# Semaphores' first values set by five engines, and a third gate buffer and a directly loaded first scale in the feed-forward stage

### What is the reference?

```python
def act_qdq(x):
    qmax = 2.0 ** (ACT_BITS - 1) - 1.0
    scale = jnp.maximum(jnp.max(jnp.abs(x)) / qmax, 1e-12)
    return jnp.clip(jnp.round(x / scale), -qmax - 1.0, qmax) * scale
...
x = act_qdq(x)
up = act_qdq(x @ lpbq_dequant(w_up).T)
gate = act_qdq(x @ lpbq_dequant(w_gate).T)
sig = fixed_qdq_u16(jax.nn.sigmoid(gate))
gate = act_qdq(gate * sig)
o = act_qdq(gate * up)
return o @ lpbq_dequant(w_down).T
```

### What was edited?

Three parts. First, in every stage the semaphores' first values are set by five engines in turn instead of GpSimd alone. Second, the loop of the gate chunks uses the input buffer `x`, which is free by then, as a third chunk buffer: the load of chunk i + 3 waits for the product of chunk i, and three loads are issued at the loop's start. Third, the attention stage reduces its maxima to one column, stores 128 values, and the feed-forward stage loads all 128 into every partition, so that one reduction along the row on VectorE gives the first scale, without GpSimd's reduction across partitions.

```diff
@@ -42,8 +42,10 @@
     def start(self):
 
 
-        for sem in self.sems:
-            self.nc.gpsimd.sem_inc(sem, 1 + self.free.get(sem.name, 0))
+        nc = self.nc
+        engines = [nc.gpsimd, nc.vector, nc.scalar, nc.tensor, nc.sync]
+        for i, sem in enumerate(self.sems):
+            engines[i % len(engines)].sem_inc(sem, 1 + self.free.get(sem.name, 0))
         self.nc.all_engine_barrier()
 
     def close(self):
@@ -826,8 +828,8 @@
                     for u in range(NU):
                         sp.wait_ge(x2ok, 1 + m * NU + u + 1)
                         sp.dma_start(x2r[m // PB, m % PB * NU + u], x2[:, u]).then_inc(stored, 16)
-            sp.wait_ge(amo, 1 + NB * NU)
-            sp.dma_start(amax_d, am[:]).then_inc(out, 16)
+            sp.wait_ge(amf, 2)
+            sp.dma_start(amax_d, am1[:]).then_inc(out, 16)
             sp.wait_ge(out, 17)
             sp.wait_ge(stored, 1 + NB * NU * 16)
 
@@ -1002,6 +1004,8 @@
                     for u in range(NU):
                         dve.wait_ge(x2ok, 1 + d * NU + u + 1)
                         nc.vector.tensor_reduce(am[:, d * NU + u:d * NU + u + 1], x2[:, u], AX.X, ALU.max, apply_absolute_value=True).then_inc(amo, 1)
+            dve.wait_ge(amo, 1 + NB * NU)
+            nc.vector.tensor_reduce(am1[:], am[:], AX.X, ALU.max).then_inc(amf, 1)
 
 
 Q16 = 32767.0
@@ -1026,6 +1030,9 @@
     def dve_part(self, nc, dve, maxima, unit=None):
         if maxima is not None:
             self.dve_column(nc, dve, maxima)
+        self.dve_chain(nc, dve, unit)
+
+    def dve_chain(self, nc, dve, unit=None):
         dve.wait_ge(self.red, 2)
         nc.vector.tensor_scalar(self.t[:], self.r[:], 1.0 if unit is None else unit, 1.0 / Q16, ALU.mult, ALU.mult).then_inc(self.chain, 1)
         dve.wait_ge(self.chain, 2)
@@ -1135,6 +1142,10 @@
 
             return v.bitcast(I16)[:, 0:CW_]
 
+        def chain(i):
+
+            return x[:].rearrange("p a d -> p (a d)") if i % 3 == 2 else g[:, i % 3]
+
         def gate_at(m):
             if held(m):
                 return z[:, chained(m) % NZ]
@@ -1142,7 +1153,7 @@
 
         @block.sync
         def _(sp):
-            sp.dma_start(amx[:], amx_d).then_inc(aml, 16)
+            sp.dma_start(amx[:], amx_d.rearrange("p o -> o p").partition_broadcast(P)).then_inc(aml, 16)
             sp.dma_start(x[:], xr[0]).then_inc(xin, 16)
             sp.dma_start(idn[:], ident).then_inc(idl, 16)
 
@@ -1157,7 +1168,7 @@
                 sp.dma_start(dst[h * P:(h + 1) * P, n * TB:(n + 1) * TB], o[:, t % NO]).then_inc(st[t % NO], 16)
 
             def load_gate(i):
-                sp.dma_start(g[:, i % 2], gate_v[i // CPH, i % CPH]).then_inc(gin[i % 2], 16)
+                sp.dma_start(chain(i), gate_v[i // CPH, i % CPH]).then_inc(gin[i % 3], 16)
 
             def store_g2(i):
                 sp.wait_ge(gm, 1 + i + 1)
@@ -1178,6 +1189,8 @@
                 sp.wait_ge(st[r], 1 + NG // NO * 16)
             load_gate(0)
             load_gate(1)
+            sp.wait_ge(trd, 1 + NB * KD)
+            load_gate(2)
             def load_g2(m):
                 h, c = source(m)
                 sp.dma_start(gate_at(m), g2_v[h, c]).then_inc(cgi[buf(m)], 16)
@@ -1224,8 +1237,8 @@
                 store_tile(t[0])
                 store_tile(t[1])
                 sp.wait_ge(pr, 1 + i + 1)
-                if i + 2 < NT_:
-                    load_gate(i + 2)
+                if i + 3 < NT_:
+                    load_gate(i + 3)
                 store_tile(t[2])
                 store_g2(i)
                 for j in t[3:]:
@@ -1271,7 +1284,6 @@
         def _(pool):
             nc.gpsimd.memset(magic[:], -MAGIC).then_inc(mset, 1)
             nc.gpsimd.memset(eps[:], EPS).then_inc(mset, 1)
-            xs.pool_part(nc, pool)
             gs.pool_part(nc, pool)
             for i in range(NT_):
                 pool.wait_ge(sg, 1 + i + 1)
@@ -1362,12 +1374,12 @@
 
             def less_magic(i):
                 act.wait_ge(a1, 1 + i + 1)
-                nc.scalar.activation(g[:, i % 2], g[:, i % 2], ACT.Identity, bias=magic[:]).then_inc(a2, 1)
+                nc.scalar.activation(chain(i), chain(i), ACT.Identity, bias=magic[:]).then_inc(a2, 1)
 
             def sigmoid(i):
                 act.wait_ge(a2, 1 + i + 1)
                 act.wait_ge(gst[i % NZ], 1 + i // NZ * 16)
-                nc.scalar.activation(z[:, i % NZ], g[:, i % 2], ACT.Sigmoid, scale=gs.s).then_inc(sg, 1)
+                nc.scalar.activation(z[:, i % NZ], chain(i), ACT.Sigmoid, scale=gs.s).then_inc(sg, 1)
 
             copy_xt(0)
             act.wait_ge(xs.ok, 2)
@@ -1441,8 +1453,8 @@
                 nc.vector.tensor_reduce(am[:, t % NG:t % NG + 1], o[:, t % NO], AX.X, ALU.max, apply_absolute_value=True).then_inc(mxd, 1)
 
             def round_gate(i):
-                dve.wait_ge(gin[i % 2], 1 + (i // 2 + 1) * 16)
-                nc.vector.tensor_scalar(g[:, i % 2], g[:, i % 2], gs.mul, MAGIC, ALU.mult, ALU.add).then_inc(a1, 1)
+                dve.wait_ge(gin[i % 3], 1 + (i // 3 + 1) * 16)
+                nc.vector.tensor_scalar(chain(i), chain(i), gs.mul, MAGIC, ALU.mult, ALU.add).then_inc(a1, 1)
 
             def round_sigmoid(i):
                 dve.wait_ge(b1, 1 + i + 1)
@@ -1450,14 +1462,15 @@
 
             def times_gate(i):
                 dve.wait_ge(b2, 1 + i + 1)
-                nc.vector.tensor_tensor(z[:, i % NZ], z[:, i % NZ], g[:, i % 2], ALU.mult).then_inc(pr, 1)
+                nc.vector.tensor_tensor(z[:, i % NZ], z[:, i % NZ], chain(i), ALU.mult).then_inc(pr, 1)
 
             def largest_g2(i):
                 dve.wait_ge(pr, 1 + i + 1)
                 nc.vector.tensor_reduce(am2[:, i:i + 1], z[:, i % NZ], AX.X, ALU.max, apply_absolute_value=True).then_inc(gm, 1)
 
             dve.wait_ge(aml, 17)
-            xs.dve_part(nc, dve, amx[:])
+            nc.vector.tensor_reduce(xs.r[:], amx[:], AX.X, ALU.max).then_inc(xs.red, 1)
+            xs.dve_chain(nc, dve)
             dve.wait_ge(xs.ok, 2)
             round_x(0)
             for n in range(NB):
```

More of the change, by code:

```diff
@@ L765, in attn0_stage @@
         r2, x2 = s.sb("r2", [P, 2, NU, D]), s.sb("x2", [P, NU, D])
-        am = s.sb("am", [P, T // P])
+        am, am1 = s.sb("am", [P, T // P]), s.sb("am1", [P, 1])
         st, mv = s.sb("st", [P, 3, NU, 6]), s.sb("mv", [P, 3, NU, 2])
@@ L772, in attn0_stage @@
         pps = s.ps("pps", [P, NU, P])
-        cst, set_, out, stored = s.sem("cst"), s.sem("set"), s.sem("out"), s.sem("stored")
+        cst, set_, out, stored, amf = s.sem("cst"), s.sem("set"), s.sem("out"), s.sem("stored"), s.sem("amf")
         yin, xin = [s.sem("yin0"), s.sem("yin1")], [s.sem("xin0"), s.sem("xin1")]
@@ L1060, in ffn_stage @@
         unit = s.sb("unit", [P, 2])
-        amx = s.sb("amx", [P, T // P])
+        amx = s.sb("amx", [P, P])
         amg, amu = s.sb("amg", [P, NG]), s.sb("amu", [P, NG])
@@ L1082, in ffn_stage @@
         st = [s.sem(f"st{n}") for n in range(NO)]
-        gin = [s.sem(f"gin{n}") for n in range(2)]
+        gin = [s.sem(f"gin{n}") for n in range(3)]
         gst = [s.sem(f"gst{n}") for n in range(NZ)]
@@ L2883, in build @@
             ("xg", [D, TAU, CW]), ("yg", [D, TAU, CW]), ("hp", [D, 2 * TAU]),
-            ("x2", [T, D]), ("amx", [P, T // P]), ("x3", [T, D]), ("x4", [T, D]),
+            ("x2", [T, D]), ("amx", [P, 1]), ("x3", [T, D]), ("x4", [T, D]),
             ("u", [DI, T]), ("z", [DI, T]), ("dt", [DI, T]), ("w", [DI, T]), ("xd", [NX, T]), ("xt", [D, T]), ("y", [DI, T]))}
```

### Where does the old version spend its time?

How to read it: one execution, slowest core, us unless ns; L and a number is a source line. 1 busy time by engine, 2 the same in 40 slices (tenths; PEclk the granted TensorE clock), 3 DMA queues, 4 the chain that set the end, 5 groups by cost and what they waited for, 6 DMA issues and landing times. The chain is left out here.

```text
span 5233.4 us, 41832 instructions
## 1 busy us (share of the span) xinstructions
PE 4217.1 (81%) x13009; PEld 2169.7 (41%) x13009; DVE 3576.6 (68%) x3920; ACT 1888.3 (36%) x2715; POOL 2738.9 (52%) x1580
## 2 busy tenths in 40 slices
PE   8997967699999199788638778778777769978886
PEld 6776865344433044333213333333333323435553
DVE  4554447322466465378759999999999967745776
ACT  1111114222344711067724443344444434413342
POOL 4445954000122011058869999999999952222221
PEclk9998987699999599898769999999999889989999
DMA  3422232422466945334451151151151134530000
GB/s 103 116 82 60 81 110 89 151 97 89 171 242 236 373 177 193 131 138 180 154 195 51 62 193 47 65 182 59 65 185 56 63 120 169 192 123 9 33 33 32
DMA packets 366824, 641.76 MB, mean 123 GB/s; under 512 B 67814, under 2 KB 153479, under 8 KB 354450
## 3 DMA queue, kind: packets, MB, share of 16 engines
q1 hardware_dynamic: 329554, 596.16, 32.7%
q10 hardware_dynamic: 37056, 43.00, 2.3%
HBM read 410.90 MB, written 228.16 MB: 122 GB/s over the span
## 5 line engine op out<-in xcount | busy, mean ns | idle before, releaser
L2177 PE MATMUL sc_yp<-sc_Z,sc_idn 128*128 128x512 f32 x2048 | 1046.6, 655 | 422.6 <-ACT sc_yo L2141 167.5
L2101 POOL TENSOR_TENSOR sc_X<-sc_Bm,sc_w 128x1024 f32<-128x1024 f32 x512 | 1190.9, 2361 | 14.2 <-issue 14.2
L2177 PEld LDWEIGHTS sc_yp<-sc_Z,sc_idn 128*128 128x128 f32 x2048 | 413.4, 208 | 1024.0 <-issue 747.8
L2123 ACT ACTIVATE sc_A<-sc_dt,keep_A 128x1024 f32<-128x1024 f32 x512 | 572.0, 1117 | 502.7 <-DVE sc_Z L2213 398.5
L1317 PE MATMUL ff_ps<-ffn_R 128*128 128x512 f32 x1536 | 675.9, 602 | 24.8 <-ACT ff_o L1361 24.0
L1317 PEld LDWEIGHTS ff_ps<-ffn_R 128*128 128x128 f32 x1536 | 294.6, 193 | 400.6 <-issue 371.1
L2213 DVE TENSOR_TENSOR sc_Z<-sc_A,sc_Cm 128x1024 f32<-128x1024 f32 x352 | 431.0, 1225 | 19.2 <-issue 7.1
L2208 DVE TENSOR_TENSOR_SCAN sc_A<-sc_A,sc_X 128x1024 f32<-128x1024 f32 x176 | 401.4, 2281 | 16.4 <-POOL sc_X L2101 16.4
L2208 DVE TENSOR_TENSOR_SCAN sc_A<-sc_A,sc_hc,sc_X 128x1024 f32<-128x1024 f32 x176 | 412.2, 2342 | 0.0
L2107 POOL TENSOR_TENSOR sc_Z<-sc_H,sc_Cm 128x1024 f32<-128x1024 f32 x160 | 376.6, 2354 | 36.3 <-DVE sc_H L2208 35.8
L71 POOL TENSOR_TENSOR gp_pbd<-gp_r,gp_msk 128x512 f32<-128x512 f32 x144 | 182.2, 1265 | 236.7 <-DVE gp_r L472 236.7
(11 more groups left out here) (352 smaller groups left out, 7352.6 us busy)
## 6 DMA issues: line engine op xcount, KB each, us to landing
sc_Bm<-d_xd SPq DMA_DIRECT2D x64, 512.0 KB, 11.6
sc_Cm<-d_xd SPq DMA_DIRECT2D x64, 512.0 KB, 13.5
ffn_gate_d<-ff_o SPq DMA_DIRECT2D x96, 256.0 KB, 2.3
ff_g<-ffn_gate_d SPq DMA_DIRECT2D x24, 1024.0 KB, 6.0
ffn_up_d<-ff_o SPq DMA_DIRECT2D x96, 256.0 KB, 6.3
ffn_g_d<-ff_z SPq DMA_DIRECT2D x24, 1024.0 KB, 6.4
ffn_R<-ffn_g_d SPq DMA_DIRECT2D x8, 3072.0 KB, 10.9
ffn_R<-ffn_up_d SPq DMA_DIRECT2D x8, 3072.0 KB, 21.4
```

Source lines behind the costliest of these rows:

```text
L2101: nc.gpsimd.tensor_tensor(X[:, k % RX], Bm[:, n], w[:, j % 2], ALU.mult).then_inc(db, 1)
L2123: nc.scalar.activation(A[:, k % 2], dt[:, j % 2], ACT.Exp, scale=keepA[:, n:n + 1]).then_inc(ex, 1)
L2177: last = nc.tensor.matmul(yp[:, e * TB:(e + 1) * TB], idn[:], Z[:, k % RZ, e * TB:(e + 1) * TB], start=(n == 0), stop=(n == NS - 1))
```

### How fast was the old version?

| | before |
|---|---|
| median of three runs | 5240.44 us (5240.23 to 5250.07) |
| profiled execution, its time / its span | 5235.22 us / 5233.4 us |
| mean granted TensorE clock | 0.908 |
| busy: TensorE, VectorE, ScalarE, GpSimd | 4217.1, 3576.6, 1888.3, 2738.9 us |
| first gate chunk's load issued | at 1350.8 us |
| rounding of the first and of the last gate chunk starts | at 1356.1 and 1681.2 us |

### Faster or slower?

Change in run time: -1.0%.

The changed kernel takes 5187.33 us (median of four runs, 5185.49 to 5188.62) against 5240.33 us (four runs, 5236.71 to 5250.07) for the kernel before: a ratio of 0.9896, 95% interval 0.9881 to 0.9911, or 47 to 62 us less. The two profiled executions have spans of 5233.4 and 5185.4 us, 48.0 us apart. The forecast was 35 us; by the medians 18 us more than that were gained, by the spans 13 us more.

The account below looks back on a forecast made before the run. The prediction took TensorE's 24.0 us of idle time to cap the gate loop's gain. Its terms, 21 + 13 + 1.5 = 35 us off 5240, gave about 5205 us, with 5188 to 5224 us for eight in ten.

Parts of the forecast that it names:

- the mechanism: Gate loop: the third buffer starts the load about 14 us earlier, so VectorE's 61.8 us wait should go; TensorE sets the gain.
- the cap: Gate loop: TensorE's idle time, 24.0 us, all waiting for ScalarE's evictions, caps the gain; 21 us of it taken.
- the first wait: Gate loop: the wait before the loop is under way stays, so 21 us of the 24.0 us is taken.
- a better number: Gate loop: a TensorE tile takes 3.5 us; iterations with three tiles need 10.5 us but get about 14 us.
- the semaphores' first values: Eight stage starts: about 385 increments, about 21 us at one engine; five engines remove up to 17 us; 13 us taken.
- the first scale: Feed-forward start: without GpSimd's reduction (5.26 us wait) the chain ends earlier, but x must still land; 1.5 us gained.
- a first-use cost: GpSimd's reduction ran 0.38 us after 6.64 us of issue; any first-use cost moves to the gate scale and should hide.
- The sum: Whole kernel: 21 + 13 + 1.5 = 35 us off 5240, about 5205 us.

### Why the prediction fell short

**The main cause.** The third buffer took the 6 us load out of the cycle that paced the gate loop, the loop that treats the gate in 24 chunks while TensorE works on the up tiles. With the loop put back on two buffers and everything else kept, the kernel took 5223.47 instead of 5187.33 us, 36.1 us more, and the stretch from the first gate load to the last up tile went back from 326.1 to 363.2 us. The cycle is seen in the timeline of the kernel before, from one chunk's load to the next (start, duration, engine, line, idle time before it):

```profile
1513.53 0.32 SPq L1160 DMA_DIRECT2D ff_g<-ffn_gate_d  x1
...
1519.53 1.29 DVE L1445 TENSOR_SCALAR ff_g<-ff_g,ff_scx 128x2048 f32<-128x2048 f32 x1 [2.05 <-DMA ff_g<-ffn_gate_d]
...
1520.85 2.00 ACT L1365 ACTIVATE ff_g<-ff_g,ff_magic 128x2048 f32<-128x2048 f32 x1 [7.90 <-DVE ff_g L1445]
...
1522.76 0.67 ACT L1361 ACTIVATE ff_o<-ff_ps,ff_scx 128x512 f32<-128x512 f32 x1
...
1523.46 0.69 DVE L1441 TENSOR_REDUCE ff_amu<-ff_o 128x1 f32<-128x512 f32 x1 [2.65 <-ACT ff_o L1361]
...
1524.07 1.22 DVE L1449 TENSOR_SCALAR ff_z<-ff_z 128x2048 f32<-128x2048 f32 x1
...
1525.32 2.29 DVE L1453 TENSOR_TENSOR ff_z<-ff_z,ff_g 128x2048 f32<-128x2048 f32 x1
...
1527.64 0.32 SPq L1160 DMA_DIRECT2D ff_g<-ffn_gate_d  x1
```

Load, round, subtract, evict a tile, take its maximum, round the sigmoid, multiply: 1527.64 - 1513.53 = 14.11 us. Each step follows the one before it, which it waits for or stands behind on its engine (the last two belong to the chunk before), and only then is a buffer free for the next load. With a third buffer the load is requested a chunk earlier and drops out. The next limit is TensorE: 760 records in 326.1 us are 0.429 us each, a tile of eight takes 3.43 us, and three chunks bring 11 tiles, 37.8 us, against 3 x 14.11 = 42.3 us before. Over 24 chunks that is an estimate of 37 us.

Not every chunk after the change runs at TensorE's pace. From 1371.64 to 1524.73 us the 13 steps from load to load take 11.8 us on average, quicker than TensorE's 12.6, and ScalarE waits for TensorE for only 7.3 us: it finds finished tiles that wait to be evicted. Once these are used up, three chunks take TensorE's 37.8 us:

```profile
1575.64 0.32 SPq L1171 DMA_DIRECT2D ff_x<-ffn_gate_d  x1
...
1613.41 0.32 SPq L1171 DMA_DIRECT2D ff_x<-ffn_gate_d  x1
```

**Right: the mechanism.** That the gate load, freed a chunk earlier, would no longer be waited for, and that TensorE would then set the limit: VectorE's wait for the gate loads went from 61.8 to 5.8 us, and TensorE is busy for 326.05 of 326.10 us.

**Wrong: the cap.** The step that failed took TensorE's recorded idle time, 24.0 us, as the most that the loop could give, and counted 21 us. The stretch gave 37.3 us. (The 3 us held back for the first wait were VectorE's; TensorE's first stall in the stretch ends at 1410.89 us, well inside the loop.) Idle time was not all of TensorE's slack: after six of its eight stalls of over 1 us in the loop its granted clock was at half for 3.4 us, and matmuls that run at half the clock count as busy. Windows of the kernel before around one of these stretches (window, its length, busy time and record count of TensorE's matmuls, its weight loads, VectorE, ScalarE and GpSimd, then the granted clock, the DMA share and GB/s):

```profile
1412.20:1415.60 3.40, 3.40 (x5) 1.33 (x4) 3.37 (x4) 2.26 (x4) 2.79 (x1) 0.50 0.21 84
1415.60:1453.10 37.50, 35.03 (x83) 15.21 (x81) 22.86 (x21) 14.46 (x14) 9.10 (x3) 1.00 0.67 238
```

At 0.50, the 1.2 GHz level, 3.40 us hold parts of five records, at 1.00, the 2.4 GHz level, about eight. The cap left out 339.33 - 326.05 = 13.3 us of longer busy time: six stretches of 3.4 us at half the clock make about 10 us of it, and the other 3 us lie at the stalls themselves, where records do not overlap (32 records after a stall took 14.00 us at a clock of 1.00, and 13.7 us at 0.429 us each). By the Trainium skill ("Perfetto Trace Analysis", Identifying the Most-Contended Engine) matmul busy time is not a good measure of how close TensorE is to its limit, because pipelined matmuls look smaller in a trace. The trace agrees that it misleads, here by records that look longer: 339.33 and 326.05 us for the same 760 records. The half clock was hardly a cost of its own: with two buffers and eight extra tiles (28.8 us of matmuls) between TensorE's up tiles the clock of the loop was 0.99, and the kernel took 5227.15 us, no less than the 5223.47 us without them (that a gain by the clock and the cost of the extra work cancelled is not excluded by this run alone). The prediction held a better number too: it gave a tile 3.5 us and saw that three tiles need 10.5 us of a 14 us iteration. Eight such iterations leave 8 x 3.5 = 28 us, already above the cap.

The Trainium skill ("Perfetto Trace Analysis", Optimization Strategy) says that a gap that keeps repeating on the engine that should be saturated can mean that there is no room for the next tile. The trace agrees: TensorE stalled for over 1 us eight times in the loop, seven of these stalls 42 to 45 us apart, and not once with a third buffer.

**Right in kind, too small: the semaphores' first values.** Forecast 13 us for setting them by five engines; with them set by GpSimd alone the kernel took 5205.41 us, 18.1 us more, and by the records the eight stage starts shrank from 35.3 to 15.4 us. The term was mis-sized at two points. The 9.8 us between the attention stage's last store and the feed-forward stage's first memset were split by a guess, 5 us for the increments, where the trace has 975.8 to 982.8 us for 90 of them and the release at 983.1, 7.3 us in all; and 415 increments were there, not about 385. Less than four fifths went away, mostly because the engines differ: TensorE's increments come 0.15 us apart, GpSimd's 79 ns, so TensorE's 18 now end last.

**Wrong: the first scale.** Forecast 1.5 us less for forming it without GpSimd; with the first scale formed as before the kernel took 5181.74 us, 5.6 us less than the changed one, and the attention stage, which ends with the store of the maxima, took 246.6 us instead of 251.7 to 254.0 us in the four kernels with the new store. The forecast looked at the reduction that falls away (5.26 us of waiting) and saw rightly that x would then be waited for (2.78 us), so that only 0.4 us were won there (8.3 to 7.9 us from the first load to the rounding). It did not price the new store: 128 pieces of 4 bytes landed after 7.8 us, the old 128 pieces of 128 bytes after 1.5 us, and the stage cannot end before. The DMA engines were idle again within 1.6 us of the new store's issue; the rest was waiting for its completion. The Trainium skill ("DMA: Bandwidth & Descriptors", Anatomy of one DMA) puts the fixed part of a transfer that GpSimd issues at about 2 us, most of it until the written memory confirms. Both stores here come from SyncE's queue; the old one's 1.5 us is near that figure, the new one's 7.8 us is not, though its time too lies behind the moving of the data. Whether the size of the pieces or their lying next to each other in DRAM makes the completion late was not tried.

**Hidden, as forecast.** The prediction let a first-use cost of GpSimd's reduction across partitions, if there is one, move to the gate scale and hide beside the gate load. The first such reduction of the stage now comes there, and it kept VectorE waiting for 0.55 us (0.49 us in the kernel before), well before the gate load landed.

**The sum.** The misses partly cancel. Measured by the spans, the loop was put 16 us too low and the stage starts 7 us too low, while the first scale, with the attention stage that stores for it, was put some 10 us too high; so the 13 us between the forecast and the spans understate how far the terms were off.

**Open.** The store makes 6.3 us, but the attention stage was 9.4 us longer in the profiled execution, with the granted clock at 0.59 instead of 0.65 and nothing else in it changed but one small reduction at its end. With the old store put back it took 246.6 us, 2.0 us more than before, at 0.62; with the new store and the loop on two buffers it took 253.1 us, also at 0.62, and these two differ by the store's 6 us. So I take the other 3.1 us for the scatter of that clock; no run isolates it.

### What carries over to other kernels?

Find the cycle that paces a loop (from a buffer's release back to its release), add up its steps, and compare it with what the next engine needs at its full clock: the difference is an estimate of what taking a step out gains. Recorded idle time of TensorE is no cap on what a loop can give: here the matmuls behind a stall ran at half the clock and still counted as busy, and 24.0 us of idle time went with 37.3 us of gain. And before making a transfer smaller, look at its pieces and at its landing: 0.5 KB in pieces of 4 bytes took longer to land here than 16 KB in pieces of 128.

### What did the hardware show that was not expected?

- A store of 128 pieces of 4 bytes to DRAM landed after 7.8 us, one of 128 pieces of 128 bytes at the same point of the kernel after 1.5 us, and the DMA engines were idle for the last 6 us of the 7.8.
- Semaphore increments in a row follow each other at a pace that depends on the engine: 79 ns on GpSimd and about 0.15 us on TensorE, though each shows only 17 to 51 ns of its own.
- With 28.8 us of extra matmuls in the two-buffer loop TensorE's granted clock there was 0.99 instead of 0.97, and the kernel took only 3.7 us longer.
